# Relative-position biases of the first tile skewed by TensorE, and the weights loaded by halves in 4 KB rows

**Profile.** How to read it: one execution, slowest core, us unless ns; L and a number is a source line. 1 busy time by engine, 2 the same in 40 slices (tenths; PEclk the granted TensorE clock), 3 DMA queues, 4 the chain that set the end, 5 groups by cost and what they waited for, 6 DMA issues and landing times.

```text
span 3438.6 us, 34049 instructions; the slowest of 8 cores (3427.0 to 3438.6 us)
## 1 busy us (share of the span) xinstructions
PE 1777.6 (52%) x9136; PEld 826.5 (24%) x9136; DVE 2102.5 (61%) x5191; ACT 855.2 (25%) x1423; POOL 1187.8 (35%) x1035
## 2 busy tenths in 40 slices
PE   2646454655546455464555555464554546556323
PEld 1322131322213132221322222132222213222000
DVE  0256657575675757567575666757566675756644
ACT  1223131321413133141312314132231313223000
POOL 0023333333333333333333333333343334333332
PEclk8676676777667676666767766676676767777655
DMA  9179999999999999999999999999999999999999
GB/s 172 46 125 169 172 172 169 171 169 174 170 168 177 168 175 171 174 169 170 174 170 174 169 176 169 169 174 170 172 170 173 172 169 173 169 171 170 172 169 159
DMA packets 155001, 572.96 MB, mean 167 GB/s; under 512 B 17472, under 2 KB 17856, under 8 KB 153920
## 3 DMA queue, kind: packets, MB, share of 16 engines
q0 software_dynamic: 148464, 550.57, 98.2%
q1 hardware_dynamic: 6352, 20.22, 1.7%
HBM read 1112.31 MB, written 8.91 MB: 326 GB/s over the span
## 4 chain that ended last, share of the span: by engine, by line
DMA 53%; PE 17%; issue 13%; DVE 10%; ACT 5%; POOL 1%; DVEq 0%; another core or an unknown queue 0%; ACTq 0%; POOLq 0%; SPq 0%
DMA ring<-expt,fi 51%; PE psA L420 6%; PE psU L605 6%; DVE ring L866 3%; DVE diagb L877 2%; POOL ring L394 1%; DMA xb<-xh 1%; ACT tb L633 1%; PE psT L413 1%; PE psA L523 1%; DMA skd<-expb 1%; PE psT L533 1%; ACT L691 1%; ACT r L702 1%; PE psA L503 1%
## 5 line engine op out<-in xcount | busy, mean ns | idle before, releaser
L394 POOL DMA_INDIRECT ring<-expt,fi x1024 | 1183.7, 1156 | 2231.3 <-PE psU L605 1915.0
L866 DVE SCALAR_TENSOR_TENSOR ring<-ring,xnb 128x1024 bf16<-128x1024 bf16 x1024 | 1247.0, 1224 | 1000.1 <-DMA ring<-expt,fi 998.6
L605 PE MATMUL psU<-ring,diagb 128*128 128x512 bf16 x2048 | 827.5, 517 | 951.1 <-DVE diagb L877 897.3
L605 PEld LDWEIGHTS psU<-ring,diagb 128*128 128x128 bf16 x2048 | 215.7, 121 | 1196.5 <-issue 1146.3
L716 ACT ACTIVATE hg<-hd 128x4 f32<-128x4 f32 (+1 forms) x259 | 53.7, 207 | 1386.3 <-DVE ring L866 1385.2
L877 DVE TENSOR_SCALAR diagb<-ident,hg,wall 128x128 bf16<-128x128 bf16 x1024 | 252.0, 321 | 12.4 <-ACT hg L716 12.4
L420 PE MATMUL psA<-wqkv,tb 128*128 128x512 bf16 x768 | 209.0, 423 | 12.1 <-ACT tb L633 9.9
L691 ACT ACTIVATE expb<-psA,nmax 128x384 bf16<-128x384 f32 x256 | 141.8, 581 | 229.1 <-DVE nmax L777 227.6
L777 DVE TENSOR_REDUCE nmax<-psA 128x1 f32<-128x384 f32 x256 | 137.7, 553 | 97.8 <-PE psA L523 97.8
L503 PE MATMUL psA<-kring,r 64*128 64x384 bf16 x256 | 105.0, 410 | 160.0 <-ACT expb L691 119.8
L716 ACT ACT_TABLE_LOAD x106 | 136.0, 1283 | 159.4 <-DVE ring L866 159.1
(11 more groups left out here) (85 smaller groups left out, 1893.5 us busy)
## 6 DMA issues: line engine op xcount, KB each, us to landing
ring<-expt,fi POOLq DMA_INDIRECT x1024, 14.9
xb<-xh SPq DMA_DIRECT2D x18, 512.0 KB, 9.9
out<-xb SPq DMA_DIRECT2D x15, 512.0 KB, 9.1
wqkv<-wqkvd POOLq DMA_DIRECT2D x3, 2048.0 KB, 32.4
wq<-wqd POOLq DMA_DIRECT2D x2, 2048.0 KB, 82.2
wout<-woutd POOLq DMA_DIRECT2D x1, 2048.0 KB, 58.9
keys<-keysd POOLq DMA_DIRECT2D x1, 1024.0 KB, 78.6
skr<-skd SPq DMA_DIRECT2D x2, 256.0 KB, 4.2
```

The lines of the kernel that those rows point to most:

```text
L394: e.indirect_dma_start(out=slot(u), out_offset=None, in_=expt[:, :], in_offset=IndirectOffsetOnAxis(ap=fi32[:, c:c + 1], axis=0),).then_in ...
L605: m = e.matmul(psU[:, 512 * half:512 * (half + 1)], diagb[:, d:d + 128], slot(i)[:, 1024 + 512 * half:1024 + 512 * (half + 1)], start=(s = ...
L866: e.scalar_tensor_tensor(out=dn, in0=dn, scalar=1.0, in1=xnb[:, D * (k % 2):D * (k % 2 + 1)], op0=AO.mult, op1=AO.mult, accum_out=hd[:, c: ...
```

**Old kernel.**

| what | before |
|---|---|
| time, median of 3 runs | 3440.45 us |
| time of the profiled execution | 3440.12 us |
| its span (slowest core; all 3427.0 to 3438.6) | 3438.6 us |
| PE busy | 1777.6 us (52%) |
| DVE busy | 2102.5 us (61%) |
| ACT busy | 855.2 us (25%) |
| POOL busy | 1187.8 us (35%) |
| DMA, mean over the span | 167 GB/s |
| chain that ended last | DMA 53%, of which gathers 51%; PE 17%; issue 13%; DVE 10% |

**Reference program.**

```python
# attention on layernorm(x)
qkv = (x @ w_qkv.T).reshape(B, L, 3, H, hd)
content = einsum('bhid,bhjd->bhij', q, k)
qE = einsum('bhld,rd->bhlr', q, rel_emb)
rel_idx = clip(i - j, -64, 64) + 64
rel_scores = take_along_axis(qE, rel_idx[None, None], axis=3)
scores = (content + rel_scores) / sqrt(hd)
scores = where((j > i) | (i - j >= 256), -inf, scores)
x = x + (softmax(scores) @ v) @ w_out.T
# experts on xn = rmsnorm(layernorm(x)) * norm_w
q = (xn @ w_q.T).reshape(b, t, 8, 2, 128)
sim1, sim2 = einsum(q[..., 0, :], keys[:, :, 0]), einsum(q[..., 1, :], keys[:, :, 1])
s1, i1 = top_k(sim1, 8); s2, i2 = top_k(sim2, 8)
fs, fi = top_k of s1[a] + s2[b] over the 64 pairs, 8, index i1[a] * 256 + i2[b]
hidden = gelu(einsum('btd,bthkd->bthk', xn, expert_down[fi])) * relu(fs)
x = x + einsum('bthk,bthkd->btd', hidden, expert_up[fi])
```

**Patch.**

- The first query tile uses the steps s1 and s2 as the others do. The write to the DRAM buffer `skd`, its zero fill and the read back with another stride are gone; its biases lie in `skr` by heads, not with heads innermost.
- `first_steps` has another order: norm and transposes of all three tiles, then the keys (half 0 of the three tiles, then half 1), the queries of the first query tile, q times the embeddings, s1, s2, and all value projections, which stood between the first tile's scores before.
- Each weight of 1024 x 1024 is one DRAM tensor in two halves of 512 output columns. A half is one transfer with a semaphore of its own, and a row in DRAM is 1024 float32 (4 KB); before, a weight was one transfer with rows of 2048 float32 (8 KB). The expert keys come in two halves too. The order is keys, queries, values, output, then the search weights and expert keys; before, it was queries, keys, values.
- SyncE loads `shift` right behind the input tiles, and `normw` at the end of the first tile's attention, after the values' weights have landed.

```diff
...
@@ -68,22 +66,29 @@
     def first_steps():
-        a = [("st", 2, 1, None), ("ln1", 2, 0, None), ("tx", 2, 0, "T0"), ("st", 0, 1, None),
-             ("ln1", 0, 0, None), ("q", 2, 0, "A0"), ("q", 2, 1, "A1"), ("tx", 0, 0, "T1"),
-             ("st", 1, 1, None), ("ln1", 1, 0, None), ("qt", 2, 0, "T0"), ("tx", 1, 0, "T1"),
-             ("qe", 2, 0, "A2"), ("qe", 2, 1, "A3"), ("qe", 2, 2, "A0"), ("qe", 2, 3, "A1"),
-             ("skew", 2, 0, None)]
+        a = []
         for j, t in enumerate((2, 0, 1)):
-            a += [("k", t, 0, f"A{(2 * j + 2) % 4}"), ("k", t, 1, f"A{(2 * j + 3) % 4}")]
-        a += [("kt", 2, 0, "T0"), ("kt", 0, 0, "T1"), ("kt", 1, 0, "T0")]
+            a += [("st", t, 1, None), ("ln1", t, 0, None), ("tx", t, 0, f"T{j % 2}")]
+        nb = 0
+        for half in range(2):
+            for t in (2, 0, 1):
+                a.append(("k", t, half, f"A{nb % 4}"))
+                nb += 1
+        a += [("q", 2, 0, "A2"), ("kt", 2, 0, "T1"), ("q", 2, 1, "A3"), ("qt", 2, 0, "T0"),
+              ("qe", 2, 0, "A0"), ("qe", 2, 1, "A1"), ("qe", 2, 2, "A2"), ("qe", 2, 3, "A3"),
+              ("kt", 0, 0, "T1"), ("kt", 1, 0, "T0")]
+        nb = 0
+        for kind, i in (("s1", 0), ("s1", 1), ("s1", 2), ("s1", 3), ("v", 0), ("s2", 0), ("s2", 1), ("s2", 2),
+                        ("s2", 3), ("v", 1)):
+            for t in ((2, 0, 1) if kind == "v" else (2,)):
+                a.append((kind, t, i, f"A{nb % 4}"))
+                nb += 1
         for kind, t, i, bank in a:
             put(kind, t, i, bank)
     def tile_steps(t):
         a = []
-        late_v = {0: [(2, 0), (2, 1)], 1: [(0, 0)], 2: [(0, 1)], 3: [(1, 0)], 4: [(1, 1)]} if t == 2 else {}
         if t > 2:
             a += [(3, "st", 1, None), (2, "ln1", 0, None), (2, "tx", 0, "T0"),
                   (4, "q", 0, "A0"), (4, "q", 1, "A1"), (4, "k", 0, "A2"), (3, "qt", 0, "T1"),
@@ -94,8 +99,6 @@
                   (2.5, "s2", 3, "A3")]
         for h in range(16):
             a.append((2, "sc", h, f"A{(h + 1) % 3}"))
-            for tv, half in late_v.get(h, []):
-                a.append((4, "v", (tv, half), "A3"))
             if h % 2 == 1:
                 p = h // 2
                 if p >= 1:
@@ -154,10 +157,7 @@
         for wt, kind, i, bank in a:
             while k >= 0 and nu < 64 * k + int(w / total * SPREAD):
                 unit()
-            if kind == "v" and t == 2:
-                put(kind, i[0], i[1], bank)
-            else:
-                put(kind, t, i, bank)
+            put(kind, t, i, bank)
             w += wt
             if t == 2 and nu < EARLY and (nu or (kind == "sel" and i == 1)):
@@ -179,10 +179,8 @@
     xh = nc.dram_tensor("xh", [NT * 128, D], F32, kind="ExternalInput").ap()
-    wqkvd = nc.dram_tensor("wqkvd", [3, 128, 8 * D], F32, kind="ExternalInput").ap()
-    woutd = nc.dram_tensor("woutd", [128, 8 * D], F32, kind="ExternalInput").ap()
-    wqd = nc.dram_tensor("wqd", [2, 128, 8 * D], F32, kind="ExternalInput").ap()
-    keysd = nc.dram_tensor("keysd", [128, 16 * NKEYS], F32, kind="ExternalInput").ap()
+    wd = [nc.dram_tensor(f"wd{i}", [2, 4, 128, 1024], F32, kind="ExternalInput").ap() for i in range(6)]
+    keysd = nc.dram_tensor("keysd", [4, 128, 1024], F32, kind="ExternalInput").ap()
     relTd = nc.dram_tensor("relTd", [128, 65], F32, kind="ExternalInput").ap()
     normwd = nc.dram_tensor("normwd", [128, D], F32, kind="ExternalInput").ap()
     identd = nc.dram_tensor("identd", [128, 3 * 128], BF16, kind="ExternalInput").ap()
...
@@ -324,36 +317,23 @@
         e.dma_start(out=relf[:, :], in_=relTd).then_inc(s_relf, 16)
         for t in range(2):
             e.dma_start(out=xtile(t), in_=xh[128 * t:128 * (t + 1), :]).then_inc(s_x[t], 16)
-        e.wait_ge(s_stgz, 1)
-        e.dma_start(out=skd.rearrange("(i w) -> i w", w=SKROW)[:, 65 * NH:SKROW],
-                    in_=skr[:, 0:63 * NH]).then_inc(s_skz, 16)
+        e.dma_start(out=shift[:, :], in_=shiftd).then_inc(s_shift, 16)
         e.dma_start(out=maskb[:, :], in_=maskd).then_inc(s_mask, 16)
         e.dma_start(out=iota8[:, :], in_=iotad).then_inc(s_iota, 16)
         for st in plan:
-            t = st.t
+            t, n = st.t, st.t - 2
             if st.kind == "x" and t + 1 < NT:
                 if t + 1 >= 5:
                     e.wait_ge(s_ost[(t + 1) % 3], 16 * ((t + 1 - 2) // 3))
                 else:
                     e.wait_ge(s_xln, 3)
+                if n == 0:
+                    e.wait_ge(s_wv[1], 16)
+                    e.dma_start(out=normw[:, :], in_=normwd).then_inc(s_normw, 16)
                 e.dma_start(out=xtile(t + 1), in_=xh[128 * (t + 1):128 * (t + 2), :]
                             ).then_inc(s_x[(t + 1) % 3], 16)
-            elif st.kind == "skew":
-                for i in range(4):
-                    b, v = filled["qe", t, i]
-                    e.wait_ge(s_free[b], v)
-                e.wait_ge(s_skz, 16)
-                e.dma_start(out=skd.rearrange("(i w) -> i w", w=SKROW)[:, 0:65 * NH], in_=stg0
-                            ).then_inc(s_skw, 16)
-                e.wait_ge(s_skw, 16)
-                for half in range(2):
-                    e.dma_start(out=skr[64 * half:64 * (half + 1), :],
-                                in_=bass.AP(skd.tensor, 64 * half * SKROW, [[SKROW - NH, 64], [1, SKROW]])
-                                ).then_inc(s_skr, 16)
-                e.dma_start(out=normw[:, :], in_=normwd).then_inc(s_normw, 16)
-                e.dma_start(out=shift[:, :], in_=shiftd).then_inc(s_shift, 16)
             elif st.kind == "out":
                 k = st.i
                 if k < NQT - 1:
@@ -373,16 +353,25 @@
     def gps(e):
-        def load(w, src, s):
-            e.dma_start(out=w.rearrange("p (a o) -> p a o", o=2048),
-                        in_=src.rearrange("p (a o) -> p a o", o=2048)).then_inc(s, 16)
-        for i, s in enumerate((s_wqq, s_wk, s_wv)):
-            load(wqkv[i], wqkvd[i], s)
-        load(wout, woutd, s_wout)
-        load(wq[0], wqd[0], s_wq[0])
-        load(keys, keysd, s_keys)
-        load(wq[1], wqd[1], s_wq[1])
+        def load(w, src, half, s):
+            e.dma_start(out=w[:, 4096 * half:4096 * (half + 1)].rearrange("p (a o) -> p a o", o=1024),
+                        in_=src[half].rearrange("a p o -> p a o")).then_inc(s, 16)
+        def load_keys(half):
+            e.dma_start(out=keys[:, 2048 * half:2048 * (half + 1)].rearrange("p (a o) -> p a o", o=1024),
+                        in_=keysd[2 * half:2 * half + 2].rearrange("a p o -> p a o")
+                        ).then_inc(s_keys[half], 16)
+        for w, src, s in ((wqkv[1], wd[1], s_wk), (wqkv[0], wd[0], s_wqq), (wqkv[2], wd[2], s_wv),
+                          (wout, wd[3], s_wout)):
+            for half in range(2):
+                load(w, src, half, s[half])
+        load(wq[0], wd[4], 0, s_wq[0])
+        load_keys(0)
+        load(wq[0], wd[4], 1, s_wq[1])
+        load(wq[1], wd[5], 0, s_wq[2])
+        load_keys(1)
+        load(wq[1], wd[5], 1, s_wq[3])
         for u in range(NU):
             k, s = divmod(u, 64)
             for i, (h0, _) in enumerate(sel_parts(k)):
@@ -414,11 +403,12 @@
                                 in_=src[:, 128 * c:128 * (c + 1)], identity=identb)
             m.then_inc(s_full[st.bank], 1)
-        def project(st, x, w, o):
+        def project(st, x, w, half):
             take(st)
             for c in range(8):
                 m = e.matmul(PS[st.bank][:, :], x[:, 128 * c:128 * (c + 1)],
-                             w[:, 1024 * c + o:1024 * c + o + 512], start=(c == 0), stop=(c == 7))
+                             w[:, 4096 * half + 512 * c:4096 * half + 512 * (c + 1)],
+                             start=(c == 0), stop=(c == 7))
             m.then_inc(s_full[st.bank], 1)
         e.wait_ge(s_ident, 16)
@@ -432,17 +422,17 @@
                 if i == 0:
                     free_after("tx", t, 0)
                 if n == 0:
-                    e.wait_ge(s_wqq, 16)
-                project(st, tb_x(t), wqkv[0], 512 * i)
+                    e.wait_ge(s_wqq[i], 16)
+                project(st, tb_x(t), wqkv[0], i)
             elif kind == "k":
                 if t <= 2:
-                    e.wait_ge(s_wk, 16)
+                    e.wait_ge(s_wk[i], 16)
                     free_after("tx", t, 0)
-                project(st, tb_x(t), wqkv[1], 512 * i)
+                project(st, tb_x(t), wqkv[1], i)
             elif kind == "v":
                 if t <= 2:
-                    e.wait_ge(s_wv, 16)
-                project(st, tb_x(t), wqkv[2], 512 * i)
+                    e.wait_ge(s_wv[i], 16)
+                project(st, tb_x(t), wqkv[2], i)
             elif kind == "qt":
                 free_after("q", t, 0)
                 free_after("q", t, 1)
@@ -466,7 +456,7 @@
                 m.then_inc(s_full[st.bank], 1)
             elif kind == "s1":
                 free_after("qe", t, i)
```

(72 more changed lines are left out.)

**After the run.** The edit saved 1.4% of the run time.

The changed kernel takes 3395.82 us (median of four runs, 3394.09 to 3400.43) against 3444.56 us of the kernel before in the same comparison (3440.13 to 3451.97). The ratio is 0.9858, 95% interval 0.9835 to 0.9882: 48.7 us faster, where 27 were forecast. (The 3440.45 us given ahead of the prediction was the median of three of these four runs.) The profiled execution took 3394.09 us; its slowest core, again core 1, has a span of 3392.5 us.

A forecast was written before the change was run, and what follows sets the result against it. The prediction took the expert gathers to bound the kernel from 300 us on; gains ahead of the first gather, 4 + 15 + 8 = 27 us, gave 3413 us, range 3401 to 3427.

The forecast's parts named there:

- The gathers set the pace from 300 us on, and an earlier first gather reaches the end one for one: Expert gathers, DMA share 1.03 at 171 GB/s from 300 us on: an earlier first gather moves the whole stream equally.
- The third tile lands at 30 to 40 us; I count 8: Input load: halved weight rows let the third tile land at 30 to 40 us, not about 49; 8 us counted.
- Scores start 48 us after the tile, a gain of 4: Start of kernel: with the tile at 49 us, scores start at 97 instead of 101.43, a gain of 4 us.
- weights not finished early are no limit: Weight loads: late weights cost nothing, as the first that the gathers' indices need are the ninth and tenth transfers.
- The score stage gives up 15 us: First tile's scores, value projections moved out: 14 heads need 17.6 us where the stage took 32.7, a gain of 15.
- The way to a slower end: Gathers from 300 us on: moved DRAM buffers cost 1% of rate, 31 us against 27 gained; about 3445 us.

**Why the prediction was wrong in size and right in direction.**

**The main cause.** The gain of 48.7 us comes chiefly from the smaller packets in which the weights move. SyncE's queue, with the input tiles, and GpSimd's queue, with the weights, share the DMA engines packet by packet. Before, while both moved, 267 weight packets of 14.6 KB went beside 262 of the tiles; after, 303 of 2.0 KB went beside 308. The third input tile, for which the keys of the first stage wait, lands at 16.3 us and not at 49.0. Shown by runs: the kernel before with nothing but the weight rows changed took 3398.3 us against 3442.4 (44.1 us of gain; the full change gains 46.6 against the same figure), and the changed kernel with each weight again one transfer, its 32 KB of a partition in one piece, took 3419.7, with the third tile back at 49.3 us. That each queue gets one packet in turn agrees with the Trainium skill, DMA: Bandwidth & Descriptors, section on queues, rings and completion order: each engine goes round the queues that have work, a packet at a time. The page means packets of several descriptors (a descriptor is one order to move bytes); that the packets which the profile counts are these is assumed, and the counts, one for one, agree with the rule. Two more runs bear the turns out: packets of 7.2 KB for the weights put the tile at 32.3 us (279 against 274 packets), and tile rows of 1 KB, with the weights' packets left at 2.0 KB, put it at 29.3 us (1136 against 1136).

**"The gathers set the pace from 300 us on, and an earlier first gather reaches the end one for one": held.** The rate is 171 GB/s in both kernels. The first gather starts 50.4 us earlier in the mean of the cores, and the mean span is 47.3 us shorter. In the other runs too, the time followed the first gather: 22.9 us earlier gave 22.7 us with all of the change but the weight rows and halves, 43.6 gave 44.1 with the rows alone. That closeness is partly luck: by the mean spans of the profiled executions these two gained 17.8 and 41.7 us, so "one for one" is shown to within some 5 us.

**"The third tile lands at 30 to 40 us; I count 8": this step failed, and is the bulk of the miss.** It brought 32.7 us, for the tile landed at 16.3. The 8 counted were also fewer than the 9 to 19 that a landing at 30 to 40 instead of 49 would give. Turns between the queues were the right mechanism, but I took the weight row from the program's text, as halved from 8 KB to 4 KB of float32. Before, the 32 KB of a partition lay in one piece in DRAM and its copy in one piece in SBUF, and a packet wrote 14.6 KB, not the 4 of a row named in the pattern. The packet shrank by seven and not by two. The trace of before had it, 157 packets for 2.34 MB of weights in the first 20 us:

```profile
q0 software_dynamic: 157, 2.34, 79.6%
```

With one packet in turn, a tile packet of 4 KB beside one of 14.6 gets 4 / 18.6 = 22% of the bytes, and beside one of 2.0 it gets 67%; 20% and 65% were measured.

**"Scores start 48 us after the tile, a gain of 4": nearly right.** They start 51.4 us after it, a gain of 1.0. The difference to 48 is 3.4 us, and TensorE has a new wait of 3.62 us, for the second half of the queries' weights. So "weights not finished early are no limit" missed too: it looked only at the search weights, which the gathers' indices need. With the tile so early, the queries' weights are the next limit.

**"The score stage gives up 15 us": mis-sized, it gave up 18.5.** From the first scores to the last pair it took 32.37 us and takes 13.86, where 17.6 were forecast. (The forecast began the last pair at 134.13 us, the row of its masks and biases; its first scores start at 133.80.) I used the pace of pairs without a value projection, 1.26 us a head. But that pace held the old layout of the biases, with heads innermost: the three bias matmuls of a head took 0.63 us and take 0.28 now that the biases of a head lie side by side, while the three mask matmuls beside them stayed at 0.34. That is 0.35 us a head, 4.9 us for 14 heads, of which 3.7 show in the stage: the last two pairs of heads are now 2.04 us apart (79.51 to 81.55) and not 2.52. The layout was in the diff, and I had passed over it. With the rows alone changed and the old layout kept, they took 0.63 still, and in the three other runs, all with the new layout, 0.28. No run changed the layout by itself.

**The sum.** 4 + 15 + 8 = 27 was forecast; 1.0 + 18.5 + 32.7 less 0.3 gives 52 us at the first gather of core 1.

**The parts do not add.** Against the same 3442.4 us, skew, bias layout and order alone bring 22.7 us, the weight rows alone 44.1, and the whole change 46.6. So the smaller packets are worth 44.1 us on the kernel before, and 23.9 when they come last, halves included (3419.7 to 3395.8). The wait of 31.18 us for the skewed biases, the most visible wait of before, was itself mostly the slow queue: the write to the DRAM buffer took 33.14 us beside the large weight packets and 7.63 beside small ones. Once the packets are small, the rest of the change brings the first gather 7 us more (123.5 to 116.7 in the mean of the cores), and at the end a difference that these runs do not resolve: 3398.3 and 3395.8 us, with overlapping ranges.

**The way to a slower end**, gathers slowed by moved DRAM buffers, did not occur: 171 GB/s in both.

**What to carry to other kernels.**

Where a small urgent transfer shares the DMA engines with a bulk one, count packets and bytes of each queue in the stretch where both move, and work out the share from the packet sizes there, not from the row that the access pattern names: here the packets followed what lay in one piece on both sides. Weights laid out in rows of 4 KB that do not touch brought the third tile three times sooner, and cost the last weights some delay that nothing waited for: they were issued at 4.9 us before and landed 90.5 us later, after the change they were issued at 11.3 and landed 90.2 later; with the weight rows alone changed, and each weight one transfer, it was 6.9 and 98.8. And before a long wait on a transfer is designed away, ask whether the transfer is slow by itself or only waits its turn.

**What the runs showed of the hardware that I had not expected.**

- Two DMA queues in steady competition moved equal numbers of packets, within a few per cent, in all six kernels: 267 and 262, 266 and 267, 279 and 274, 303 and 308, 1136 and 1136, and in the kernel before with the weight rows alone changed 508 and 509 from 10 to 20 us. The packets of one were up to four times the other's (14.6 KB against 0.95 MB / 262 = 3.6 KB). In the last kernel 6 to 8 us showed 113 weight packets to 15, and 8 to 10 us 81 to 55; the changed kernel, too, showed 118 to 25 from 6 to 8 us. What held SyncE's queue there is open.
- Packets of 2.0 KB written (4 KB read) for the weights did not lower the rate while both queues moved: in 8 to 16 us both queues together moved 219 GB/s, against 187 in 22 to 48 us before with 14.6 KB packets. The mix of the queues differs, so this is no measure of the packet size alone. Over the whole load, the last weights landed 98.8 us after their issue with nothing but the weight rows changed, against 90.5 before, and 90.2 in the changed kernel, whose weights are issued in halves.
- A matmul whose moving operand (here the biases) steps by 32 bytes from one bf16 element to the next was slower: three of them 0.63 us against 0.28 side by side, with a granted clock of 0.95 in that stretch before (120 to 140 us) and 1.00 after (60 to 80 us), near the upper level of 2.4 GHz, and the mask matmuls beside them at 0.34 in both. The Trainium skill, SBUF — State Buffer, section on the DMA port swizzle, names lines of 16 bytes, each crossing of which costs; the direction agrees, but no run here tried other steps.
